# A graph network's two bounded scatters: rows that fell out by a bound now go to rows beyond the nodes

## The chip, the cores and the metric

One core of one Trainium2 chip runs the kernel. The metric is the device time of one execution in microseconds (us); lower is better.

## The reference

50,000 nodes have 128 features each; 25,000 edges, sorted by destination, have a source, a destination, a type of 8 and 128 features. Two relational layers and three graph convolutions are computed for all nodes, each block behind a layer norm and a ReLU and with a residual:

```python
def _rgcn_layer(h, src, dst, et, W, SW, b, activate, residual):
    msg = jnp.einsum('nc,rco->rno', h, W)[et, src]
    out = h @ SW + jax.ops.segment_sum(msg, dst, num_segments=N)
    ...
def _graph_conv(h, edge_fea, src, dst, inv_sqrt_deg, W, b, residual, act):
    agg = jax.ops.segment_sum(h[src] + edge_fea, dst, num_segments=h.shape[0])
    rst = (agg @ W + b) * inv_sqrt_deg
    ...
h = jnp.maximum(_layernorm(x, axis=-1), 0.0)
x = x + _L0_gnn_ref(h, edge_index, edge_type_8, ...)
h = jnp.maximum(_layernorm(x, axis=-1), 0.0)
x = x + _L1_gnn_ref(h, edge_attr_128, src, dst, ...)
```

## The kernel before

The edges are padded to 25,088 and stand in 196 tiles of 128 (TILES, P); a place in them is called a slot. A node that is the destination of an edge has its state in the slot of its last edge; the other nodes' results need no edges and are computed densely. NP = 50,176 is the number of nodes with padding, EP = 25,088 the number of slots. The padded edges all have the node 50,000 as destination.

The stages follow one another, with a barrier between them:

1. `setup` (0 to 18 us) loads the edge lists, computes masks and turns rows of indices into columns: VectorE makes `end_rf`, PE transposes it (when `ready_rows` is set), VectorE casts the columns into `end_idx`, `ends_idx` and others. `link` (L299) is a helper that lets VectorE wait for the instruction that it just issued. `end_rf` (L325) holds, for each slot, its destination node where the slot is the node's last, and the destination plus SKIP (1 << 20) where the next slot has the same destination (`inner` is 1). GpSimd meanwhile fills some constants and stores `row_of_node`, a table in DRAM of one 4-byte row number for each node, with each node's own number (L290 to L293).
2. `dense_and_slots` (18 to 616 us) runs the dense part on SP, PE, VectorE and ScalarE, in 98 groups of 512 nodes. GpSimd alone runs the slot chain beside it: `put` scatters the row number of each slot to `row_of_node[end_idx]` (L643), in 28 groups of 7 tiles; then, when all of these have landed, `get` gathers `row_of_node` at each edge's source (L659) and copies the answer into `state_idx` (L650). A group of `put` waits until the group two before has landed (`slots_put`), since it uses the same half of `id_now` and `row_now`. VectorE computes `slot_idx` from `state_idx` at the end (L534 to L538).
3. `relational(1)` and `relational(2)` (616 to 1636 us): for each tile GpSimd issues two gathers (L774, L776).
4. `conv(3)`, `conv(4)`, `conv(5)` (1636 to 2771 us): for each tile GpSimd gathers the states of the sources (L1096 in conv(3), without a bound; L1100 in the other two, with the bound EP - 1, by which sources that are no slots are left out). In conv(5) it also scatters the result of a tile to `out[end_idx]` (L1106), in turn with the gathers and eight tiles (PUT) behind them. The ring of results has 14 tiles (RING); VectorE writes the result of a tile at L1176 when the scatter of 14 tiles before has landed.

All indirect transfers are issued by GpSimd's instruction stream, in the order of the program; there is no scheduler. The two scatters (L643, L1106) give a bound of NP - 1 on the index and `oob_is_err=False`: a row whose index lies above, by SKIP, is dropped.

## Time and profile before

| | |
|---|---|
| time, median of 3 runs | 2773.72 us (2771.69 to 2777.95) |
| the profiled execution | 2772.83 us; its span 2771.0 us |
| busy | PE 1853.7 us (67%), VectorE 1717.2 (62%), ScalarE 1190.3 (43%), GpSimd 2033.7 (73%) |
| DMA | 413.77 MB, mean 149 GB/s |
| GpSimd's DMA queue | 62784 packets, 85.13 MB, 11.6% of the 16 DMA engines' span |

In the rows an instruction stands with its line (L643), its engine and operation, and out<-in by the program's names. POOL is GpSimd, DVE is VectorE, ACT is ScalarE, SP is SyncE; POOLq is the sequencer of POOL. In brackets stands the idle time of the engine just before an instruction and what ended it; "issue" means that nothing which the profile shows was waited for. For an indirect transfer of POOL the duration is that of POOL's instruction, not of the data on its way.

### The profile page before, as it was taken

The page shows a single profiled execution, that of the slowest core. Times are in us where ns is not written, and L with a number is a line of the kernel's source. Part 1 is how long each engine was busy: PE and PEld are TensorE (multiplying, and loading weights), DVE is VectorE, ACT ScalarE, POOL GpSimd, SP SyncE. Part 2 cuts the span into 40 slices and gives each one's busy share as a digit, 9 for nine tenths or more (in the row PEclk, how much of TensorE's full clock was granted, in tenths as well). Part 3 has the DMA queues.
Part 4 walks back from the last instruction along what each step waited for, and adds up shares of the span by engine and source line. Part 5 has one row for each costly group of instructions (what it writes and reads, how often), then busy time and mean ns, then how long its engine had stood idle before and what let it go on. Part 6 is the DMA issues. An engine that isn't in the chain of part 4 may idle for free. (4 is left out here: it accounts for less than half of the span.)

```text
span 2771.0 us, 48276 instructions
## 1 busy us (share of the span) xinstructions
PE 1853.7 (67%) x9815; PEld 1546.0 (56%) x9815; DVE 1717.2 (62%) x6277; ACT 1190.3 (43%) x3555; POOL 2033.7 (73%) x2086
## 2 busy tenths in 40 slices
PE   5778789208888888799999975565555544434443
PEld 4556677207777777688888865554455532322322
DVE  7778899306666666588888876666566633333332
ACT  5778899301111111477777763343333321101010
POOL 5767677767777777677777757776777767777777
PEclk9999999659999999899999996766666655555555
DMA  8999988313444443344444436666455432222221
GB/s 190 230 254 260 275 288 300 108 29 119 129 132 132 132 126 120 110 144 156 156 144 150 150 128 202 197 202 182 152 158 158 151 96 77 76 80 75 76 81 49
DMA packets 268355, 413.77 MB, mean 149 GB/s; under 512 B 53468, under 2 KB 141186, under 8 KB 268216
## 3 DMA queue, kind: packets, MB, share of 16 engines
q1 hardware_dynamic: 201906, 325.53, 38.2%
q0 software_dynamic: 62784, 85.13, 11.6%
q10 hardware_dynamic: 3526, 1.64, 0.2%
q8 instruction: 41, 0.67, 0.1%
q14 instruction: 98, 0.80, 0.1%
HBM read 249.81 MB, written 180.46 MB: 155 GB/s over the span
## 5 line engine op out<-in xcount | busy, mean ns | idle before, releaser
L1002 PE MATMUL r_y_ps<-w,r_ht_masked 128*128 128x256 f32 x3136 | 753.7, 384 | 0.0
L1211 PE MATMUL c_t_ps<-ident,state 128*128 128x128 f32 x588 | 251.4, 428 | 560.4 <-DMA state<-h_table,slot_idx 435.8
L1002 PEld LDWEIGHTS r_y_ps<-w,r_ht_masked 128*128 128x128 f32 x3136 | 574.4, 193 | 63.5 <-issue 0.2
L1158 DVE TENSOR_TENSOR_SCAN c_agg_t<-joins,c_agg_t,c_t_ps 128x128 f32<-128x128 uint8 x585 | 279.3, 477 | 527.2 <-PE c_t_ps L1213 518.6
L1100 POOL DMA_INDIRECT state<-h_table,slot_idx x392 | 421.2, 1074 | 139.7 <-issue 95.7
L1211 PEld LDWEIGHTS c_t_ps<-ident,state 128*128 128x128 f32 x588 | 113.1, 192 | 650.0 <-DMA state<-h_table,slot_idx 515.6
L1191 ACT ACTIVATE c_shift<-gb,isd_col 128x128 f32<-128x128 f32 x588 | 179.9, 386 | 447.3 <-DVE c_res L1166 438.3
L1220 PE MATMUL c_p_ps<-gw,c_agg_t 128*128 128x128 f32 x1176 | 342.6, 391 | 3.4 <-DVE c_out_h L1176 3.2
L946 ACT ACTIVATE r_odd<-r_y_ps,odd_col 128x128 f32<-128x128 f32 x392 | 143.7, 367 | 422.3 <-PE r_y_ps L1002 419.8
L1220 PEld LDWEIGHTS c_p_ps<-gw,c_agg_t 128*128 128x128 f32 x1176 | 292.2, 305 | 8.7 <-DVE c_agg_t L1158 4.9
L842 DVE SCALAR_TENSOR_TENSOR r_msg<-r_a_ps,join_col,r_msg 128x128 f32<-128x128 f32 x390 | 136.7, 350 | 252.4 <-PE r_a_ps L995 249.7
L1096 POOL DMA_INDIRECT state<-h_table,state_idx x196 | 212.1, 1082 | 81.1 <-issue 42.7
L1106 POOL DMA_INDIRECT result<-c_out_h,end_idx x196 | 213.9, 1091 | 59.9 <-issue 48.3
L643 POOL DMA_INDIRECT row_of_node<-row_now,id_now x196 | 195.8, 999 | 81.9 <-issue 57.6
L659 POOL DMA_INDIRECT row_got<-row_of_node,id_now x196 | 197.5, 1007 | 75.2 <-issue 53.9
L774 POOL DMA_INDIRECT r_src_h<-p_table,r_idx_now x196 | 197.5, 1008 | 73.9 <-issue 46.3
L776 POOL DMA_INDIRECT r_dst_row<-in_x,r_idx_now x196 | 195.0, 995 | 59.7 <-issue 52.1
L774 POOL DMA_INDIRECT r_src_h<-h_table,r_idx_now x196 | 187.3, 956 | 68.5 <-issue 54.9
L776 POOL DMA_INDIRECT r_dst_row<-p_table,r_idx_now x196 | 187.2, 955 | 59.8 <-issue 44.5
L1213 PE MATMUL c_t_ps<-ident,c_edge 128*128 128x128 f32 x588 | 230.9, 393 | 0.0
L1176 DVE SCALAR_TENSOR_TENSOR c_out_h<-c_p_ps,isd_col,c_res 128x128 f32<-128x128 f32 x588 | 193.2, 330 | 0.2
L1011 PE MATMUL r_t_ps<-ident,r_src_h 128*128 128x128 f32 x392 | 114.2, 292 | 106.9 <-DMA r_src_h<-h_table,r_idx_now 60.4
(131 smaller groups left out, 3972.1 us busy)
## 6 DMA issues: line engine op xcount, KB each, us to landing
h_table<-h_ring SPq DMA_DIRECT2D x196, 256.0 KB
c_edge<-in_edge SPq DMA_DIRECT2D x84, 448.0 KB, 3.7
x_ring<-in_x SPq DMA_DIRECT2D x98, 256.0 KB
p_table<-p_out_ring SPq DMA_DIRECT2D x98, 256.0 KB
result<-res_ring SPq DMA_DIRECT2D x98, 256.0 KB
r_pair_bc<-pairs SPq DMA_DIRECT2D x56, 448.0 KB
c_res<-h_table SPq DMA_DIRECT2D x56, 448.0 KB
h_table<-c_out_h SPq DMA_DIRECT2D x56, 448.0 KB
```

The lines of the kernel that those rows point to most:

```text
L643: pool.indirect_dma_start(self.row_of_node[:, :], bass.IndirectOffsetOnAxis(ap=id_now[:, h, k:k + 1], axis=0), row_now[:, h, k:k + 1], Non ...
L659: pool.indirect_dma_start(row_got[:, h, k:k + 1], None, self.row_of_node[:, :], bass.IndirectOffsetOnAxis(ap=id_now[:, h, k:k + 1], axis=0 ...
L774: pool.indirect_dma_start(src_h[:, j, :], None, src_table[:, :], bass.IndirectOffsetOnAxis(ap=idx_now[:, j, 0:1], axis=0)).then_inc(src_go ...
L776: pool.indirect_dma_start(dst_row[:, j, :], None, dst_table[:, :], bass.IndirectOffsetOnAxis(ap=idx_now[:, j, 1:2], axis=0)).then_inc(dst_ ...
L1002: last = nc.tensor.matmul(y_ps[s][:, 0:2 * P], ht_masked[:, (j - Y) % 7, q, :], w[:, 2 * q:2 * q + 2, :].rearrange("c r o -> c (r o)"), st ...
L1096: pool.indirect_dma_start(state[:, n, :], None, source[:, :], bass.IndirectOffsetOnAxis(ap=idx[:, n:n + 1], axis=0)).then_inc(gathered[n % ...
L1100: pool.indirect_dma_start(state[:, n, :], None, source[:, :], bass.IndirectOffsetOnAxis(ap=idx[:, n:n + 1], axis=0), bounds_check=EP - 1, ...
L1106: pool.indirect_dma_start(self.out[:, :], bass.IndirectOffsetOnAxis(ap=self.end_idx[:, n:n + 1], axis=0), out_h[:, n % RING, :], None, bou ...
L1158: nc.vector.tensor_tensor_scan(along(agg_t[:, s, :], n), along(self.joins[:, n * P:(n + 1) * P], n), along(t_ps[s][:, 0:P], n), agg_t[:, p ...
L1211: nc.tensor.matmul(t_ps[s][:, 0:P], state[:, n, :], self.ident[:, :], start=True, stop=False, is_transpose=True)
L1213: nc.tensor.matmul(t_ps[s][:, 0:P], edge[:, r, :], self.ident[:, :], start=False, stop=True, is_transpose=True).then_inc(t_done, 1)
L1220: nc.tensor.matmul(p_ps[s][:, 0:P], agg_t[:, s, :], w[:, :], start=True, stop=True).then_inc(p_done, 1)
```

## The change

Both scatters lose their bound. `row_of_node` gets EP more rows, and so does the result (the host takes the first 50,000 rows, as before). The index of a slot that used to be dropped is now NP plus the slot's own number, so that each such row goes to a row of its own beyond the nodes. For this GpSimd fills `spare_i` with NP plus the slot number ahead of its other work in `setup`, and VectorE computes `end_rf` as inner * (spare - dst) + dst, in four instructions in place of one. The gathers are not touched.

```diff
-        self.row_of_node = dram("row_of_node", [NP, 1], I32)
+        self.row_of_node = dram("row_of_node", [NP + EP, 1], I32)
...
             def _(pool):
+
+                pool.iota(spare_i[:, :, :], pattern=[[HALF * P, 2], [1, P]], base=NP, channel_multiplier=P).then_inc(spare_set, 1)
                 pool.memset(self.ident[:, :], 0.0).then_inc(ident_set, 1)
...
-                pool.dma_start(self.row_of_node.rearrange("(p j) a -> p (j a)", p=P), node_ids[:, :]).then_inc(ids_stored, 16)
+                pool.dma_start(self.row_of_node[0:NP, :].rearrange("(p j) a -> p (j a)", p=P), node_ids[:, :]).then_inc(ids_stored, 16)
...
-                nc.vector.scalar_tensor_tensor(out=end_rf[:, :, :], in0=inner[:, :, :], scalar=SKIP, in1=dst_rf[:, :, :],
-                                               op0=ALU.mult, op1=ALU.add).then_inc(ready_rows, 1)
+                v.wait_ge(spare_set, 1)
+                link(nc.vector.tensor_copy(spare_f[:, :, :], spare_i[:, :, :]))
+                link(nc.vector.tensor_tensor(spare_f[:, :, :], spare_f[:, :, :], dst_rf[:, :, :], ALU.subtract))
+                link(nc.vector.tensor_tensor(beyond[:, :, :], inner[:, :, :], spare_f[:, :, :], ALU.mult))
+                nc.vector.tensor_tensor(end_rf[:, :, :], beyond[:, :, :], dst_rf[:, :, :], ALU.add).then_inc(ready_rows, 1)
...
                         pool.indirect_dma_start(self.row_of_node[:, :], bass.IndirectOffsetOnAxis(ap=id_now[:, h, k:k + 1], axis=0),
-                                                row_now[:, h, k:k + 1], None, bounds_check=NP - 1, oob_is_err=False).then_inc(slots_put[h], 16)
+                                                row_now[:, h, k:k + 1], None).then_inc(slots_put[h], 16)
...
                     pool.indirect_dma_start(self.out[:, :], bass.IndirectOffsetOnAxis(ap=self.end_idx[:, n:n + 1], axis=0),
-                                            out_h[:, n % RING, :], None, bounds_check=NP - 1,
-                                            oob_is_err=False).then_inc(scattered[n % RING], 16)
+                                            out_h[:, n % RING, :], None).then_inc(scattered[n % RING], 16)
...
-    out = nc.dram_tensor("result", [NP, P], F32, kind="ExternalOutput").ap()
+    out = nc.dram_tensor("result", [NP + EP, P], F32, kind="ExternalOutput").ap()
```

On VectorE the change stands in `setup`, ahead of the row that PE waits for (`end_rf`). Before:

```order
L321 TENSOR_TENSOR inner<-dst_rf,next_rf 98x256
L322 COPY firsts<-dst_qf 128x128
L323 TENSOR_TENSOR same_q<-dst_qf,prev_qf 128x196
L325 SCALAR_TENSOR_TENSOR end_rf<-inner,dst_rf 98x256
L328 SCALAR_TENSOR_TENSOR count_q<-same_q,ones_q 128x196
```

Changed:

```order
L326 TENSOR_TENSOR inner<-dst_rf,next_rf 98x256
L327 COPY firsts<-dst_qf 128x128
L328 TENSOR_TENSOR same_q<-dst_qf,prev_qf 128x196
L331 CAST spare_f<-spare_i 98x256
L332 TENSOR_TENSOR spare_f<-spare_f,dst_rf 98x256
L333 TENSOR_TENSOR beyond<-inner,spare_f 98x256
L334 TENSOR_TENSOR end_rf<-beyond,dst_rf 98x256
L336 SCALAR_TENSOR_TENSOR count_q<-same_q,ones_q 128x196
```

One row became four, and the scan `count_q` with all that follows it stands behind them.

On GpSimd the change stands at the start of `setup` and, by the shape of the target, at the scatters. Changed, the start and the first group of `put`:

```order
L275 IOTA spare_i 98x256
L276 MEMSET ident 128x128
L277 MEMSET eps 128x1
L278 MEMSET ones 128x128
...
L646 COPY id_now<-end_idx 128x7
L647 COPY row_now<-slot_row 128x7
L651 DMA row_of_node<-row_now,id_now 75264x1 x7
```

The IOTA is new ahead of the MEMSETs; the put's rows are the ones of before (L638, L639, L643) with a target of 75,264 rows in place of 50,176. Of GpSimd's instructions that only write a register, 224 fewer stand in the program: one for each scatter in its text (28 in the text of `put`, part of it a loop, and 196 in conv(5)).

## Rows read from the trace of the kernel before

**Rows 1.** Busy time by stretch: length, then PE, PEld, DVE, ACT, POOL, PEclk, DMA, GB/s.

```profile
18.00:306.00 288.00, 214.82 (x1392) 174.72 (x1393) 220.41 (x1142) 230.12 (x588) 205.75 (x252) 0.96 1.02 235
...
316.00:512.00 196.00, 165.65 (x1106) 134.59 (x1106) 181.24 (x899) 184.19 (x480) 142.30 (x164) 0.97 0.83 297
512.00:608.00 96.00, 0.00 (x0) 0.00 (x0) 0.30 (x2) 2.90 (x8) 68.08 (x87) 0.50 0.04 9
...
2229.00:2769.00 540.00, 216.49 (x784) 160.11 (x784) 169.97 (x420) 59.41 (x194) 416.22 (x392) 0.50 0.26 76
```

**Rows 2.** Who waited for whom: total us, times, longest; DVE from 500 us, POOL throughout.

```profile
DVE is_slot L534 <- POOL state_idx L650: 97.0, 1, 97.0
...
POOL r_src_h L774 <- issue: 101.2, 332, 0.3
POOL row_of_node L643 <- issue: 57.6, 164, 7.8
```

**Rows 3.** The same of POOL from 2240 us on, the last convolution.

```profile
POOL result L1106 <- issue: 48.3, 158, 0.3
POOL state L1100 <- issue: 47.9, 157, 0.3
```

**Rows 4.** POOL's indirect transfers by line and stretch: ns min/median/max, first and last start.

```profile
L643 POOL DMA_INDIRECT row_of_node<-row_now,id_now x196: 967/972/1375, 19.3 to 304.9; - x196
...
L659 POOL DMA_INDIRECT row_got<-row_of_node,id_now x196: 951/955/1523, 316.2 to 604.6; - x196
...
L774 POOL DMA_INDIRECT r_src_h<-h_table,r_idx_now x196: 951/955/1022, 616.8 to 1108.2; - x196
...
L1096 POOL DMA_INDIRECT state<-h_table,state_idx x196: 951/955/1882, 1658.3 to 1929.0; - x196
...
L1100 POOL DMA_INDIRECT state<-h_table,slot_idx x194: 1003/1007/1748, 1944.2 to 2228.9; - x194
...
L1100 POOL DMA_INDIRECT state<-h_table,slot_idx x188: 1003/1032/1035, 2240.0 to 2752.0; - x188
...
L1106 POOL DMA_INDIRECT result<-c_out_h,end_idx x188: 1002/1012/1700, 2241.3 to 2753.3; - x188
...
L1106 POOL DMA_INDIRECT result<-c_out_h,end_idx x8: 969/972/987, 2754.6 to 2763.6; - x8
```

**Rows 5.** POOL in order of time: start, duration, engine, line; idle before it.

```profile
28.01 0.20 POOL L638 COPY id_now<-end_idx 128x7 int32<-128x7 int32 x1
29.16 0.98 POOL L643 DMA_INDIRECT row_of_node<-row_now,id_now  x1 [0.82 <-POOL row_now L639]
...
37.79 0.20 POOL L638 COPY id_now<-end_idx 128x7 int32 x1
...
315.23 0.19 POOL L655 COPY id_now<-ends_idx 128x7 int32<-128x7 int32 x1 [9.35 <-DMA row_of_node<-row_now,id_now]
...
325.77 0.96 POOL L659 DMA_INDIRECT row_got<-row_of_node,id_now  x1 [0.75 <-POOL id_now L655]
```

**Rows 6.** The setup in order of time, DVE and one row of POOL.

```profile
2.72 0.45 POOL L290 IOTA node_ids<- 128x392 int32 x1
...
7.92 0.29 DVE L311 CAST dst_rf<-dst_r 98x256 f32<-98x256 int32 x1
...
10.54 0.42 DVE L321 TENSOR_TENSOR inner<-dst_rf,next_rf 98x256 f32<-98x256 f32 x1
...
11.01 0.36 DVE L323 TENSOR_TENSOR same_q<-dst_qf,prev_qf 128x196 f32<-128x196 f32 x1
...
11.40 0.43 DVE L325 SCALAR_TENSOR_TENSOR end_rf<-inner,dst_rf 98x256 f32<-98x256 f32 x1
...
17.00 0.28 DVE L357 TENSOR_TENSOR sw<-sw,ident 128x128 f32<-128x128 f32 x1
```

**Rows 7.** POOL's DMA queue (packets, MB, share), and the last scatters' landing.

```profile
q0 software_dynamic: 62784, 85.13, 11.6%
...
DMA to landing us min/median/max: 2.2/2.2/2.2
```

More of the change, by code:

```diff
@@ L192, in setup @@
             joins_r = sb("joins_r", [HALF, 2, P], U8)
+            spare_i = sb("spare_i", [HALF, 2, P], I32)
+            spare_f = sb("spare_f", [HALF, 2, P])
+            beyond = sb("beyond", [HALF, 2, P])
             pair_r = sb("pair_r", [HALF, 2, R // 2, P], U8)
@@ L214, in setup @@
             dst_loaded, edges_loaded, weights_loaded = sem("dst_loaded"), sem("edges_loaded"), sem("weights_loaded")
-            ident_set, ready_rows, cols_done = sem("ident_set"), sem("ready_rows"), sem("cols_done")
+            ident_set, ready_rows, cols_done, spare_set = sem("ident_set"), sem("ready_rows"), sem("cols_done"), sem("spare_set")
             dve = sem("setup_dve")
```

## The prediction

> **What bounds the kernel now.** I read the busy time by stage first, then who waits for whom, then single lines of POOL. The stretches [rows 1] show two stages in which the other engines don't set the pace. From 316 to 512 us PE, DVE and ACT are all busy. From 512 to 608 us they have nothing to do, DMA is at 0.04, and POOL alone works on. That is the tail of the dense stage's slot chain (196 scatters on L643, then 196 gathers on L659). VectorE waited 97.0 us for its last copy [rows 2]. So what POOL saves on L643 between 18 and 306 us ends the stage earlier, with some 97 us of cover before the dense work would end last. The other stage is the last convolution, 2229 to 2769 us: POOL is busy 416 of 540 us, PE 216, DVE 170, and the rest of POOL's time is a gap of 0.3 us ahead of each of its 392 transfers. No wait of POOL there is longer than 0.3 us [rows 3]: a row "issue" is the gap itself. So each nanosecond of a POOL transfer there is on the path too. Together 392 scatters lie on paths that end last, and both of their lines change.
>
> **The prices.** The third view takes single lines [rows 4]. An unbounded gather takes 955 ns in the median, with 4-byte rows (L659) as with 512-byte rows (L1096). A bounded gather alone takes 1007 ns (L1100 in the second convolution, the first of its two rows). The bound is the only thing in which L1096 and L1100 differ, so it costs a gather 52 ns. A bounded scatter takes 972 ns, with 4-byte rows (L643) and with 512-byte rows when it runs alone (the last eight of L1106). In the last convolution a gather and a scatter alternate: the gather takes 1032 ns and the scatter 1012 ns, so each change of kind costs something, 25 + 40 = 65 ns a pair. The long ones (up to 1700 ns) are single, and I leave them as they are. An unbounded scatter stands in no row. Dropping as such costs no POOL time: 87 of the last tile's 128 rows are dropped (25,088 slots hold 25,000 edges, and 87 of the 88 padded rows are not the last of their node), and the last eight scatters, this one among them, all lie between 969 and 987 ns. What can be saved is the bound, not the rows.
>
> **Part by part.**
>
> *The bound on L643 and L1106.* From above the saving is the 52 ns that it costs a gather, which would put a scatter at 919 ns, below any indirect transfer in the trace. From below it is nothing, since the scatter with its bound is already 35 ns under the gather with one; a loss is the rival below. The nearest row to an unbounded scatter is the unbounded gather's 955 ns, 17 ns under the bounded scatter; the nearest to the bound alone is the gather's 52 ns. I take 26 ns, half of the latter and between the two. L643: 196 x 0.026 = 5.1 us. L1106: 196 x 0.026 = 5.1 us, if changing kind still costs 65 ns.
>
> The profiler's end of such an instruction, says the Trainium skill (Perfetto Trace Analysis, "DMA Instruction — SWDGE (GPSIMD)"), is when the last of two cores has written its descriptors. By that rule a shorter test on one core changes nothing where the other ends last, and the sum would be that of the first rival; no row here tells the two cores apart.
>
> *The register write for the bound.* The sequencer does one ahead of each bounded transfer. Most run ahead and cost nothing: the longest gap of kind "issue" is 0.3 us with it (L1100, L1106) [rows 3] and without (L774) [rows 2]. The first of a group of seven comes behind a wait, and there the gap is 0.82 us in the puts against 0.75 us in the gets [rows 5]. 28 groups x 0.07 = 2.0 us saved. Bounds: nothing, if the copy ahead makes the difference, and 2.0.
>
> *Setup.* One SCALAR_TENSOR_TENSOR becomes a CAST and three TENSOR_TENSORs, each of the first three waited for. The row ahead ends at 11.37 and the old one starts at 11.40 us, so a link costs 0.03 us [rows 6]. A CAST of this shape takes 0.29 us (L311), a TENSOR_TENSOR 0.42 us (L321): (0.29 + 0.03) + 2 x (0.42 + 0.03) = 1.22 us until the last of the four starts where the one stood, and the next instruction follows a start as before. Everything behind it on DVE moves by this much: the counts, the columns that PE transposes when ready_rows is set, SP's three stores, and L357, DVE's last, which ends at 17.28 us ahead of the barrier. So +1.2 us on the path. Bounds: 1.2, or 0.7 if the three overlap by half.
>
> The new wait on spare_set holds nobody: POOL makes this IOTA first, even its last one (L290) ends at 3.17 us today, and DVE comes to the wait at 11.4 us. Behind it stand DVE's whole chain, PE's transposes and SP's stores, which is why it has to be early. The IOTA delays POOL's setup by some 0.45 us (L290, a larger one), its plain transfer into row_of_node included; that transfer has until the barrier behind L357, some 13 us. Without that cover it would cost 0.45 us.
>
> *The rows that are now written.* Counting the reference's destinations, 5,401 of 25,088 rows were dropped (19,686 nodes have an edge, and one padded row is kept). POOL's queue shows 62,784 packets [rows 7], 32 for each of 1,960 indirect transfers and 64 more, so a dropped row took no packet away from its transfer. In the puts 5,401 x 4 B = 22 KB are added. In the last convolution 5,401 x 512 B = 2.8 MB are added to a stage that moves 76 GB/s at a DMA share of 0.26 [rows 1], and a scatter lands 2.2 us after its issue [rows 7] while its buffer is wanted again 14 tiles (some 37 us) later. I cost this at nothing; without cover, 2.8 MB at the 297 GB/s of the 316 to 512 us stretch are 9 us.
>
> *What is late next.* In the puts POOL waits at each group for the landing of the group two before. The last put landed 9.35 us after its end, and a group takes 9.78 us (28.01 to 37.79) [rows 5]. A group shortened by 7 x 0.026 + 0.07 = 0.25 us still leaves 0.18 us, so the gain passes; at the full 52 ns the margin is just gone. In the last convolution the other engines are less than half busy, and a scatter is issued eight tiles behind its gather, so nothing else comes forward.
>
> **Sum:** -5.1 - 5.1 - 2.0 + 1.2 = -11.0 us. The profiled execution took 2772.83 us (span 2771.0), which gives 2761.8; it lies 0.9 us under the median of the three runs, 2773.72. I forecast **2762 us**, 0.4% faster. About 0.2% (5.5 us) is what a measurement of this kernel can tell from no change. At 52 ns the sum is -20.4 - 2.0 + 1.2 = -21.2, or 2752.
>
> **Rivals.**
>
> *The bound costs a scatter nothing.* Then only 1.2 - 2.0 = -0.8 us is left: 2772 us. For it: 972 ns is only 17 over the unbounded gather's 955, which may be a floor that both kinds share; even then 392 x 0.017 = 6.7 us more are saved, 2765. Against it: the one clean pair of rows shows 52 ns. Up to 12 ns a scatter (392 x 0.012 + 0.8 = 5.5 us) the result is no change. Chance 0.24.
>
> *Changing kind costs more.* Bounded gathers now alternate with unbounded scatters, which differ in direction and in the bound. If the 65 ns a pair comes from going over to another path in POOL's program, it may grow. Doubled, 188 pairs x 0.065 = 12.2 us in the last convolution; with nothing saved on the bound that is 12.2 - 0.8 = +11.4, or 2784 us. It decides from 0.034 us a pair on (6.3 us over 188 pairs, with nothing saved), and from 0.088 us with my 26 ns. For it: the 25 and 40 ns are there, on every pair. Against it: L774 alternates with a gather of another table and takes 955 ns as well [rows 4], so the cost is tied to direction, which stays as it is. Chance 0.09.
>
> *Puts land later.* If the rows beyond the nodes made each put land 1 us later, 26 groups would wait 1 - 0.43 = 0.57 us each, 15 us: with nothing saved 2787 us. For it: DMA is at its limit in this stretch (1.02), and the margin is 0.43 us. Against it: 22 KB in no more packets. Chance 0.04.
>
> That the scatters keep their bound after all is excluded: the register writes are gone from POOL's program with it.
>
> **How the numbers follow.** The forecast's own case, a saving between 12 and 52 ns a scatter, has 0.63, and spans 2752 to 2767 us. Faster by over 0.2%: 0.63. Within 0.2%: 0.24. Slower: 0.09 + 0.04 = 0.13. The range reaches from 2751 (the full 52 ns, with a microsecond off) to 2775 us (the first rival, with the 2 to 3 us by which runs differ); what is left out is most of the slower cases and a little below.
>
> **What would show it.** Right: the median of the two scatter lines falls, to about 946 ns alone and 986 ns between gathers; the bounded gather stays at 1007 and 1032; the slot chain's last copy comes some 6 us earlier (7.1 - 1.2); the last convolution is some 5 us shorter; the register writes of both lines are gone and POOL's gap stays at 0.3. Wrong: scatter medians unchanged (first rival), gathers over 1032 ns in the last convolution (second), idle time ahead of the puts' copies named as a wait for row_of_node (third). One stall of 7.8 us ahead of a single put, of which the profile names no cause, stands in the profiled execution [rows 2]; a profile without it shows a stage that much shorter for no reason of the change.

## The result, and the profile after

| | before | after |
|---|---|---|
| time, median of 5 runs each | 2773.69 us (2771.69 to 2777.95) | 2786.38 us (2779.11 to 2787.74) |
| the profiled execution (span) | 2772.83 us (2771.0) | 2787.08 us (2785.2) |

The ratio is 1.0038, with a 95% interval of 1.0025 to 1.0050: **the changed kernel is slower**, by about 10.5 us. The forecast was 2762 us with a range of 2751 to 2775.

After the change the lines are L651 (put, before L643), L646 and L647 (its copies, L638 and L639), L667 (get, L659), L663 (its copy, L655), L658 (its last copy, L650), L1104 (unbounded gather, L1096), L1108 (bounded gather, L1100), L1114 (the result's scatter, L1106).

The indirect transfers of the changed kernel: nanoseconds min/median/max, first and last start.

```profile
L651 POOL DMA_INDIRECT row_of_node<-row_now,id_now x196: 965/969/1562, 19.4 to 307.1; - x196
...
L667 POOL DMA_INDIRECT row_got<-row_of_node,id_now x196: 951/956/1528, 321.3 to 612.9; - x196
...
L1104 POOL DMA_INDIRECT state<-h_table,state_idx x196: 951/955/1844, 1667.9 to 1941.6; - x196
...
L1108 POOL DMA_INDIRECT state<-h_table,slot_idx x191: 1003/1032/1796, 2249.4 to 2766.2; - x191
...
L1114 POOL DMA_INDIRECT result<-c_out_h,end_idx x188: 997/1012/1767, 2255.4 to 2767.5; - x188
...
L1114 POOL DMA_INDIRECT result<-c_out_h,end_idx x9: 965/970/1012, 2767.5 to 2777.8; - x9
```

A put takes 969 ns where it took 972, a scatter of the result 1012 as before [rows 4]: without its bound a scatter is 3 ns shorter or not shorter at all. Three nanoseconds are no more than such medians differ between kernels: in the experiments below the puts without a bound take 969 to 972 ns as long as they stand in their loop, those with one 970 to 979. The gathers are where they were.

Who waited for whom in the changed kernel, VectorE and then POOL: total us, times, longest.

```profile
DVE is_slot L542 <- POOL state_idx L658: 84.7, 1, 84.7
...
POOL row_of_node L651 <- issue: 57.9, 162, 8.7
POOL row_of_node L651 <- POOL row_now L647: 21.3, 28, 0.8
...
POOL id_now L663 <- DMA row_of_node<-row_now,id_now: 12.2, 1, 12.2
...
POOL id_now L646 <- DMA row_of_node<-row_now,id_now: 3.7, 5, 1.5
```

The last row is the one that the prediction had named as the mark of its third rival: copies of a put that wait for `row_of_node`. In the profile of before, no copy of a put waited for a landing. The last put now lands 12.2 us after its end, where it took 9.35 us [rows 5].

POOL in order of time in the changed kernel: start, duration, line, and in brackets the idle time before.

```profile
28.09 0.21 POOL L646 COPY id_now<-end_idx 128x7 int32<-128x7 int32 x1
...
29.18 0.99 POOL L651 DMA_INDIRECT row_of_node<-row_now,id_now  x1 [0.76 <-POOL row_now L647]
...
37.83 0.20 POOL L646 COPY id_now<-end_idx 128x7 int32 x1
...
320.29 0.19 POOL L663 COPY id_now<-ends_idx 128x7 int32<-128x7 int32 x1 [12.18 <-DMA row_of_node<-row_now,id_now]
...
615.69 0.19 POOL L658 COPY state_idx<-row_got 128x7 int32<-128x7 int32 x1 [1.68 <-DMA row_got<-row_of_node,id_now]
```

A group of puts that waits for nothing takes 9.74 us (28.09 to 37.83) where it took 9.78, and the gap ahead of its first put is 0.76 us where it was 0.82 [rows 5]. The chain's last copy starts at 615.69 us; in the kernel before it started at 607.48. This 8.2 us is read off the two timelines in four parts: the first copy starts 0.2 us later, the puts take 2.1 us longer, the last landing 2.8, the gets 3.2.

Busy time by stretch in the changed kernel: length, then PE, PEld, DVE, ACT, POOL, PEclk, DMA, GB/s.

```profile
18.00:306.00 288.00, 207.73 (x1260) 166.97 (x1260) 200.43 (x1037) 207.33 (x528) 203.24 (x251) 0.92 1.03 217
316.00:512.00 196.00, 174.13 (x1171) 142.38 (x1170) 181.57 (x915) 189.11 (x491) 139.61 (x159) 0.97 0.86 301
512.00:608.00 96.00, 11.73 (x73) 8.83 (x71) 18.76 (x85) 17.45 (x47) 69.27 (x88) 0.59 0.17 58
2243.00:2783.00 540.00, 216.56 (x784) 160.60 (x784) 169.82 (x420) 59.31 (x194) 416.42 (x392) 0.50 0.27 81
```

Beside the puts (18 to 306 us) the dense work went on with 217 GB/s where it had 235 [rows 1], at the same DMA share. It has work left after 512 us, where PE had none, and VectorE begins to wait for the chain some 20 us later (615.7 - 84.7 = 531.0 us, before 607.5 - 97.0 = 510.5). These are single profiles: e12 below, whose puts are those of before, moves 225 GB/s from 20 to 300 us, where before has 237 and the change 220, and VectorE's wait begins there at 519 us. The last convolution is as long as it was: POOL's 416 us in 540, and from its first gather to its last scatter 535.0 us after 534.7, although 2.7 MB more are written (87.87 MB in POOL's queue, before 85.13 [rows 7]).

The setup of the changed kernel, VectorE.

```profile
10.34 0.29 DVE L331 CAST spare_f<-spare_i 98x256 f32<-98x256 int32 x1
10.66 0.43 DVE L332 TENSOR_TENSOR spare_f<-spare_f,dst_rf 98x256 f32<-98x256 f32 x1
11.13 0.42 DVE L333 TENSOR_TENSOR beyond<-inner,spare_f 98x256 f32<-98x256 f32 x1
11.59 0.42 DVE L334 TENSOR_TENSOR end_rf<-beyond,dst_rf 98x256 f32<-98x256 f32 x1
...
17.18 0.28 DVE L365 TENSOR_TENSOR sw<-sw,ident 128x128 f32<-128x128 f32 x1
```

From the first of the four to the last it is 11.59 - 10.34 = 1.25 us. In this execution VectorE came there about 1 us earlier than in the one before (10.34, where the old row started at 11.40 [rows 6]), so the end of the setup moved by 0.2 us only.

The chain thus holds 8.2 of the 14.2 us between the two spans. The other 6.0 us are in stages whose code is the same: 1.5 us in the second relational layer, 3.0 in the first convolution, 1.3 in the second. The first convolution took 284.9 us here and 281.9 before; in the profiles of the kernels below that leave its code as it is it took between 277.2 and 284.3 us, so I give no cause to these.

### The profile page after: what moved, and what is told of

Read it like the earlier page. It is cut to its first block and busy times, and to the rows that moved or that the text cites. A ratio compares the mean times of both kernels' runs of the same rounds, so it can differ in the third digit from the quotient of the medians.

```text
span 2785.2 us, 47889 instructions
## 1 busy us (share of the span) xinstructions
PE 1867.7 (67%) x9815; PEld 1560.6 (56%) x9815; DVE 1719.7 (62%) x6280; ACT 1191.1 (43%) x3555; POOL 2043.0 (73%) x2087
## 3 DMA queue, kind: packets, MB, share of 16 engines
q0 software_dynamic: 62784, 87.87, 11.7%
## 5 line engine op out<-in xcount | busy, mean ns | idle before, releaser
L1108 POOL DMA_INDIRECT state<-h_table,slot_idx x392 | 422.9, 1079 | 139.4 <-issue 99.7
L1104 POOL DMA_INDIRECT state<-h_table,state_idx x196 | 215.1, 1098 | 81.0 <-issue 44.2
L1114 POOL DMA_INDIRECT result<-c_out_h,end_idx x196 | 214.0, 1092 | 59.9 <-issue 47.1
L667 POOL DMA_INDIRECT row_got<-row_of_node,id_now x196 | 199.6, 1018 | 75.2 <-issue 53.3
L651 POOL DMA_INDIRECT row_of_node<-row_now,id_now x196 | 194.9, 994 | 81.0 <-issue 57.9
## 6 DMA issues: line engine op xcount, KB each, us to landing
h_table<-h_ring SPq DMA_DIRECT2D x196, 256.0 KB, 10.5
```

The costliest lines, as they stand in the source:

```text
L651: pool.indirect_dma_start(self.row_of_node[:, :], bass.IndirectOffsetOnAxis(ap=id_now[:, h, k:k + 1], axis=0), row_now[:, h, k:k + 1], Non ...
L667: pool.indirect_dma_start(row_got[:, h, k:k + 1], None, self.row_of_node[:, :], bass.IndirectOffsetOnAxis(ap=id_now[:, h, k:k + 1], axis=0 ...
L1104: pool.indirect_dma_start(state[:, n, :], None, source[:, :], bass.IndirectOffsetOnAxis(ap=idx[:, n:n + 1], axis=0)).then_inc(gathered[n % ...
L1108: pool.indirect_dma_start(state[:, n, :], None, source[:, :], bass.IndirectOffsetOnAxis(ap=idx[:, n:n + 1], axis=0), bounds_check=EP - 1, ...
L1114: pool.indirect_dma_start(self.out[:, :], bass.IndirectOffsetOnAxis(ap=self.end_idx[:, n:n + 1], axis=0), out_h[:, n % RING, :], None).the ...
```

## The experiments

Theories held against each other at the start: **T**, the bound is not what a scatter's time consists of (the first rival), and **W**, the rows that are now written make the puts land later (the third). Rivals to W were that the larger tensors lie worse in memory, and that the loss lies in the last convolution. Each profile below is of one execution; every ratio is against the kernel before, timed on the same chip.

**First: which scatter, and the bound or the rows.** e1 gives both scatters of the changed kernel their bound back (rows dropped again, setup and sizes as changed), e2 the put alone, e3 the last convolution alone.

```diff
-  row_now[:, h, k:k + 1], None).then_inc(slots_put[h], 16)
+  row_now[:, h, k:k + 1], None, bounds_check=NP - 1, oob_is_err=False).then_inc(slots_put[h], 16)
...
-  out_h[:, n % RING, :], None).then_inc(scattered[n % RING], 16)
+  out_h[:, n % RING, :], None, bounds_check=NP - 1, oob_is_err=False).then_inc(scattered[n % RING], 16)
```

> The changed kernel with the bound NP - 1 put back on both scatters: the new index row, the longer setup and the larger tables stay, and the rows beyond the nodes are dropped again. Theory W (a dropped row that is really written to row_of_node makes the puts land later and slows the dense stage's transfers): the 1.2 us of setup alone is left, 2773 to 2777 us; the last put lands 9 to 10 us after its end and the dense work ends near 510 us. Rival L (the larger tables lie elsewhere in DRAM, and the second relational layer and the two convolutions behind it, 1.5 + 3.0 + 1.3 us longer in the changed profile, pay for it): 2779 to 2783 us, with the same three stages longer than before.

> The changed kernel with the bound NP - 1 put back on the puts (L643's scatter) alone; the last convolution's scatter stays unbounded and writes its 5,401 rows. Theory W: as with both bounds, 2773 to 2778 us, the last convolution at 535 us as before. Theory C (the 2.8 MB that the last convolution now writes cost time): 2780 us or more, with the last convolution longer. Rival L: 2779 to 2783 us.

> The changed kernel with the bound NP - 1 put back on the last convolution's scatter alone; the puts write all their rows. Theory W: all of the loss stays, 2783 to 2788 us, the last put lands 11 us or more after its end and the dense work ends near 530 us. Theory C: back to 2775 us.

e4 keeps all rows written and brings back only the test, with a bound that drops nothing:

```diff
+  bounds_check=NP + EP - 1, oob_is_err=False
```

> The changed kernel with a bound of NP + EP - 1 on both scatters: POOL tests each index and writes the register, and every row is still written. If the rows written are what costs (theory W), the time is the changed kernel's or up to 2 us more (28 groups with 0.82 us ahead of the first put in place of 0.76): 2784 to 2790 us, with scatters at 972 and 1012 ns. If taking the test away cost something (rival: the unbounded transfer is handled otherwise by POOL and lands later), 2773 to 2778 us.

Measured: e1 1.0010 (1.0001 to 1.0020), e2 1.0008 (0.9998 to 1.0018), e3 1.0030 (1.0019 to 1.0040), e4 1.0034 (1.0021 to 1.0047). On that chip the kernel before took 2779.41 us, 5.7 us more than in the result, so the expected times have to be read as ratios to it. The put of e4, with its test:

```profile
L651 POOL DMA_INDIRECT row_of_node<-row_now,id_now x196: 967/970/1432, 19.6 to 308.8; - x196
```

The gaps ahead of the first put of each of its 28 groups:

```profile
POOL row_of_node L651 <- POOL row_now L647: 23.1, 28, 0.9
```

The loss goes with the put's rows: dropping them again (e2) takes it away, to within what the setup costs (1.25 us are 0.0005), dropping those of the last convolution (e3) does not. It does not go with the test: e4 has it and is as slow as the change, and its put takes 970 ns against 969 without a test. T and W held.

**Second: why 22 KB should cost 8 us.** e5 spreads the spare rows: rows of one put lie 784 bytes apart, where those of a tile lay within 512 bytes.

```diff
-  pool.iota(spare_i[:, :, :], pattern=[[HALF * P, 2], [1, P]], base=NP, channel_multiplier=P)
+  pool.iota(spare_i[:, :, :], pattern=[[HALF, 2], [TILES, P]], base=NP, channel_multiplier=1)
```

> The changed kernel with the rows beyond the nodes in another order: slot f of tile t goes to NP + 196 f + t in place of NP + 128 t + f, so that the dropped rows of one tile no longer lie side by side in row_of_node but 784 bytes apart. Theory W1 (each 4-byte row written to DRAM has its price, wherever it lies): as the changed kernel, 0.25 to 0.45% over before, last copy of the slot chain near 616 us. Rival W2 (writes of one transfer to neighbouring bytes get into each other's way): back to 0.05 to 0.15% over before, last copy near 610 us.

e6 is the kernel before with a bound of 0 on its puts: none but a row with index 0 is written. Its output lacks what flows along edges from nodes that are destinations, and nearly all gathers of the last two convolutions are dropped as well.

```diff
-  row_now[:, h, k:k + 1], None, bounds_check=NP - 1, oob_is_err=False)
+  row_now[:, h, k:k + 1], None, bounds_check=0, oob_is_err=False)
```

> The kernel before with a bound of 0 on the puts: all their rows are dropped, so row_of_node keeps each node's own number and the output lacks what flows through the slots; the work after the slot chain is the same in kind. Theory W1: the price goes by the rows that are written, 5,401 of them cost about 7 us, so without the other 19,687 the dense work moves at 290 GB/s or more in the stretch of the puts, the last put lands under 7 us after its end, and the stage ends 10 us or more earlier, less what POOL's own pace (1.27 us a put) keeps: 2755 to 2768 us against 2774 for before. Rival W2: the rows of the nodes are no burden, 2770 us or more. The scatter's own duration stays at 972 ns in both.

e7 is the kernel before with nothing but the larger `row_of_node` and result.

> The kernel before with nothing changed but the sizes of row_of_node and of the result (EP more rows each). Theory W: no change, within 0.1%. Rival L (where the tables lie in DRAM): 0.1% or more over before, as with both bounds put back. The difference to that run is the price of the longer setup, 1.2 us by the profile.

e8 writes the slot chain of the kernel before out: no loop and no copies, the transfers read and write `end_idx`, `slot_row`, `ends_idx` and `state_idx` themselves, and groups still wait for the landing two groups back.

```diff
-  pool.tensor_copy(id_now[:, h, :], self.end_idx[:, bass.ds(g * U, U)])
...
+  for g in range(G):
+      h = g % 2
+      wait_for(pool, slots_put[h], 16 * U * (g // 2))
+      for n in range(g * U, g * U + U):
+          pool.indirect_dma_start(self.row_of_node[:, :], bass.IndirectOffsetOnAxis(ap=self.end_idx[:, n:n + 1], axis=0),
+                                  self.slot_row[:, n:n + 1], None, bounds_check=NP - 1, oob_is_err=False).then_inc(slots_put[h], 16)
```

> The kernel before with the slot chain written out tile by tile: the 392 transfers take their indices straight from end_idx, ends_idx and slot_row and gather into state_idx, so the copies of each group of seven and the wait for them go (28 x 1.1 us in the puts, 28 x 1.3 us in the gets); the puts still drop by the bound and a group still waits for the landing of the group two before. If POOL's chain is what ends this stage, it gets shorter by 40 to 65 us, down to the end of the dense work near 510 to 530 us at the most: 2705 to 2735 us. If the landing of the puts (9 us) sets the pace of a group in place of its 8.9 us of issue, the gain stays near the lower figure. Rival: the dense work gets slower by the same amount as POOL writes faster, and little is gained.

Measured: e5 1.0001 (0.9989 to 1.0013), e6 0.9924 (0.9911 to 0.9937), e7 0.9990 (0.9981 to 1.0000), e8 0.9761 (0.9747 to 0.9775). The sizes cost nothing that shows (e7). With the same number of rows written, only elsewhere, the loss is gone (e5), and in its waits the landing is shorter than before the change:

```profile
POOL id_now L663 <- DMA row_of_node<-row_now,id_now: 6.3, 1, 6.3
...
POOL id_now L646 <- DMA row_of_node<-row_now,id_now: 1.0, 1, 1.0
```

So what costs is not a row that is written but one written near others of the same transfer: the spare rows of a tile, 28 in the mean, lie within 512 bytes. e6 shows that the nodes' own rows, which lie close together in `row_of_node` as the destinations are sorted (some 100 of a put within about 1 KB), cost more than the spare ones do: without them the landing is 2.8 us and the dense work moves 295 GB/s. This is what W1 expected of e6, and its alternative, that the nodes' rows are no burden, fell; e5 is the run that speaks against W1.

e6 also shows what the register write costs. With a bound of 0 its trace has no such write of POOL's sequencer ahead of the puts, while the kernel before and e4 have 196, and the gaps ahead of the 28 first puts are as short as in the change:

```profile
POOL row_of_node L643 <- POOL row_now L639: 21.4, 28, 0.8
```

e8's chain ends some 56 us earlier (the first relational gather starts at 560.7 us in place of 616.8 [rows 4]), and the dense work moves 237 GB/s as before, so the rival to e8 fell. The span is 65.2 us shorter; the other 9 us are in later stages, whose gathers take 11 ns less although their code is the same (944 ns in place of 955).

**Third: the nodes' own rows.** e9 is the kernel before, with node n at row (n mod 128) x 392 + n/128 of `row_of_node`; `put_idx` and `get_idx` are computed in setup.

```diff
-  pool.iota(node_ids[:, :], pattern=[[1, NP // P]], base=0, channel_multiplier=NP // P)
+  pool.iota(node_ids[:, :], pattern=[[P, NP // P]], base=0, channel_multiplier=1)
...
+  nc.vector.tensor_scalar(lane_i[i][:, :], ids, P - 1, None, ALU.bitwise_and)
+  nc.vector.tensor_scalar(col_i[i][:, :], ids, 7, None, ALU.arith_shift_right)
...
-  pool.tensor_copy(id_now[:, h, :], self.end_idx[:, bass.ds(g * U, U)])
+  pool.tensor_copy(id_now[:, h, :], self.put_idx[:, bass.ds(g * U, U)])
```

> The kernel before, only with row_of_node's rows in another order: node n at row (n mod 128) x 392 + n/128, so that the nodes of one put lie 1568 bytes apart where they lay side by side. 8 more instructions of VectorE in setup (2 to 3 us). Theory neighbouring bytes: what made the puts land late is that the 4-byte rows of one transfer lie side by side, and the nodes' own rows do so in the kernel before as well. Then the last put lands in 3 to 6 us in place of 9.35, the dense work moves 260 to 300 GB/s during the puts in place of 217 to 247, it ends at 450 to 490 us in place of some 510, the gets have less beside them at their end, and the slot chain ends some 8 to 12 us earlier (without the longest stalls of gets and puts): 2764 to 2770 us, ratio 0.996 to 0.9985. Rival, only the spare rows have such a price, or any row has it wherever it lies: landing 9 us, dense end 510 us, time 2 to 3 us longer by the setup, ratio 1.001.

e10 is this order with the chain written out as in e8; e11 the change with the chain written out (edits as above); e12 the kernel before with `bounds_check=NP + EP - 1` on the gather of L1096.

> The written-out slot chain (0.9761) and the other order of rows together. Neighbouring bytes: the puts' waits (8.2 us in 12 waits) are nearly gone and the last landing falls from 5.79 to some 3 us, so the chain ends some 10 us earlier, less 2 to 3 us of setup: ratio 0.973 to 0.975. Rival, the order does nothing: waits 8 us, landing 6 us, ratio 0.977.

> The written-out slot chain with the change's targets: spare rows side by side beyond the nodes, no bound on the two scatters. Theory that the landing is what is slowed: groups of puts now follow one another faster than they land, so the puts' waits grow from 8.2 us to 30 us or more and the chain's end moves with them: ratio 0.982 to 1.0. Rival, the loss of the change lies only in the dense work that ends later and makes the last gets slow: the dense work ends at some 527 us, before the chain (551 us), so that nothing is lost: ratio 0.975 to 0.977.

> The kernel before with a bound that drops nothing (NP + EP - 1) on the third stage's gather, the first convolution's (L1096), which has none. If the test costs a gather its 52 ns, these 196 gathers go from 955 to 1007 ns and the stage is some 10 us longer; if it is the rows left out that cost a gather 52 ns, they stay at 955 ns, and the difference that the prediction halved was never one of the test.

Measured: e9 0.9973 (0.9960 to 0.9986), as the theory of neighbouring bytes had it, at 293 GB/s and with a landing of 3.6 us:

```profile
POOL id_now L669 <- DMA row_of_node<-row_now,id_now: 3.6, 1, 3.6
```

"Side by side" has to be read with care here. Counted from the reference's destinations, 3,834 pairs of rows in one put still touch in e9 (nodes n and n + 128; in the kernel before it is 7,682 pairs), and about a fifth of its rows touch a row of the put before. Neither shows a cost; what is gone is the crowd of some 100 rows in about 1 KB.

e10 0.9754 (0.9739 to 0.9769), not told apart from e8: where the expected 10 us went is in the groups of the puts (busy time, mean ns; idle time before them), of e8 and then of e10.

```profile
L639 POOL DMA_INDIRECT row_of_node<-slot_row,end_idx x196 | 194.8, 994 | 85.3 <-issue 63.3 <-POOLq L117 13.8 <-DMA row_of_node<-slot_row,end_idx 8.2
```

```profile
L653 POOL DMA_INDIRECT row_of_node<-slot_row,put_idx x196 | 205.2, 1047 | 77.1 <-issue 61.3 <-POOLq L117 15.5 <-DMA row_of_node<-slot_row,put_idx 0.3
```

The waits fell from 8.2 to 0.3 us as expected, but the puts themselves take 205.2 us in place of 194.8, with the same median of 972 ns: single ones are longer beside dense work that moves 294 GB/s (237 in e8). In the loop this is smaller: 193.5 to 198.6 us in the kernels with 220 to 242 GB/s, 197.8 to 200.0 in those with 288 to 295. e11 0.9780 (0.9766 to 0.9795), between its two expectations. Its waits:

```profile
POOL state_idx L655 <- DMA row_of_node<-slot_row,end_idx: 13.1, 1, 13.1
POOL row_of_node L647 <- DMA row_of_node<-slot_row,end_idx: 5.8, 9, 1.0
```

The puts' waits did not grow to 30 us, they were 5.8 (8.2 in e8), so this part of the expectation fell; the last landing is 13.1 us (5.8 in e8). Its chain ends 8.6 us later than e8's: 7.3 us of this are the landing and 1.5 the later start of the first put (19.5 us, 18.0 in e8), and the dense work ended 32.9 us ahead of the chain. The two ratios' intervals overlap, so between e8 and e11 only the profiles show a loss.

e12, the gather with a test that drops nothing:

```profile
L1096 POOL DMA_INDIRECT state<-h_table,state_idx x196: 1003/1007/1902, 1665.3 to 1945.6; - x196
```

955 ns became 1007 [rows 4], and the stage took 291.2 us in place of 281.9. The 52 ns are the test's, as the prediction had read them; a scatter just does not pay them.

**Last: all rows apart, and how near is near.** e13 is the change with all 75,264 rows of `row_of_node` in the other order (row n at (n mod 128) x 588 + n/128), nodes and spare rows alike: no row is dropped, and of the rows of one put only nodes n and n + 128 still lie side by side.

```diff
+  pool.iota(node_ids[:, :], pattern=[[P, (NP + EP) // P]], base=0, channel_multiplier=1)
+  nc.vector.scalar_tensor_tensor(out=self.put_idx[:, :], in0=lane_i[0][:, :], scalar=float((NP + EP) // P), in1=col_i[0][:, :],
+                                 op0=ALU.mult, op1=ALU.add)
```

> The change (no bound on either scatter, all rows written), with all 75264 rows of row_of_node in another order: row n at (n mod 128) x 588 + n/128, nodes and spare rows alike, so that neighbours lie 2352 bytes apart. Some 6 more instructions of VectorE in setup. Theory neighbouring bytes: what a put costs depends on how its rows lie, not on how many are written. Then it does as the kernel before in the other order (0.9973): landing some 3.6 us, no waits of the puts' copies for row_of_node, 275 to 302 GB/s during the puts, slot chain end some 600 us, ratio 0.996 to 0.9985. Rival, each row written costs by itself as well: landing 5 us or more, under 270 GB/s, and the ratio 0.999 to 1.002, as far above 0.9973 as the change was above the kernel before.

Measured: 0.9968 (0.9958 to 0.9979), the loss turned into a gain. Its waits, VectorE's and POOL's:

```profile
DVE is_slot L553 <- POOL state_idx L669: 139.8, 1, 139.8
...
POOL id_now L674 <- DMA row_of_node<-row_now,id_now: 3.6, 1, 3.6
```

No copy of a put waits, the last put lands in 3.6 us, and the dense work is done 139.8 us ahead of the chain, where it was 84.7. The rival (each row written costs by itself) fell: 128 written rows to a put cost no more here than some 100 in e9.

e14, e16 and e15 are e9 with 8, 16 and 32 neighbouring nodes left side by side (n mod 32, 16 and 8 in place of n mod 128).

> The kernel before with node n at row (n mod 32) x 1568 + n/32: the 256 or so neighbouring nodes that a put covers lie in 32 places 6272 bytes apart, with 8 nodes in 32 bytes at each (the other order of e9 has 128 places with 2 nodes in 8 bytes). If only rows in the same few bytes hinder each other and a handful does little: landing 3 to 5 us and over 280 GB/s, as e9. If 8 in 32 bytes are already as bad as side by side: landing 8 to 10 us and 225 to 242 GB/s from 20 to 300 us.

> As e14 and e15, with node n at row (n mod 16) x 3136 + n/16: 16 places 12.5 KB apart, 16 nodes in 64 bytes at each. If the step lies at some size of up to 64 bytes that is written at a time, and 32 bytes is under it: landing 8 us or more and 225 to 242 GB/s from 20 to 300 us, as e15. If it lies above 64 bytes: landing 3 to 4 us and over 280 GB/s, as e14. If it is gradual: in between, 4 to 8 us and 242 to 280 GB/s.

> The same with node n at row (n mod 8) x 6272 + n/8: 8 places 25 KB apart, with 32 nodes in 128 bytes at each. By the theory of neighbouring bytes this is nearer to the kernel before: landing 6 to 10 us and 225 to 270 GB/s. If it is the spread over the whole table that helps (far places), it is as e9: landing 3.6 us and 290 GB/s.

e17 is e13 with the chain written out.

> The written-out chain, no bound on either scatter, all rows written, and all 75264 rows in the other order of e13. Theory: how many rows are written does not matter once they lie apart, and the written-out puts without a bound take 958 ns (e11) where those with one took 972 (e8, e10): 196 x 0.014 = 2.7 us less than e10's 0.9754, so 0.974 to 0.9755, landing 4 to 5 us. Rival, writing costs once the puts follow each other faster: landing over 8 us and ratio 0.977 or more, as e11.

Measured: e17 0.9766 (0.9750 to 0.9781), its put at 958 ns as expected and the landing at 3.2 us; the ratio is not told apart from e8 and e10, so the 2.7 us that the bound should give there are not shown (its setup is also longer: the first put starts at 21.1 us, in e10 at 19.7). Of e8, e10 and e17, the fastest three, none is shown to be ahead of the others.

The traffic between 20 and 300 us: packets, MB, and share of the 16 DMA engines' time of the queue that carries the dense work. Before the change:

```profile
DMA packets 42202, 66.29 MB, mean 237 GB/s; under 512 B 10011, under 2 KB 10011, under 8 KB 42172
...
q1 hardware_dynamic: 36184, 65.88, 100.4%
```

The changed kernel:

```profile
DMA packets 39595, 61.53 MB, mean 220 GB/s; under 512 B 9721, under 2 KB 9721, under 8 KB 39567
...
q1 hardware_dynamic: 33579, 61.14, 101.8%
q0 software_dynamic: 5988, 0.11, 2.1%
```

e9, the kernel before with its nodes apart:

```profile
q1 hardware_dynamic: 44737, 81.48, 86.1%
```

e13, all rows written and apart:

```profile
DMA packets 51022, 82.24 MB, mean 294 GB/s; under 512 B 11062, under 2 KB 11062, under 8 KB 50987
...
q1 hardware_dynamic: 44906, 81.79, 86.3%
q0 software_dynamic: 6081, 0.11, 1.6%
```

e14 (8 nodes in 32 bytes), e16 (16 in 64) and e15 (32 in 128):

```profile
q1 hardware_dynamic: 44839, 81.66, 87.9%
```

```profile
q1 hardware_dynamic: 44081, 80.29, 95.6%
```

```profile
q1 hardware_dynamic: 35635, 64.90, 100.8%
```

A packet of the dense work takes 1.004 x 16 x 280 / 36,184 = 0.124 us before, 0.136 us in the changed kernel, 0.086 us in e9 and e13, and 0.088, 0.097 and 0.127 us in e14, e16 and e15. POOL's packets are as many in all and take about 2% of the time; it is the others' packets that they make slow. Between 16 nodes in 64 bytes and 32 in 128 the landing goes from 4.1 to 8.8 us (about 0.4 of the nodes are written, 19,686 of 50,000, so that is some 6 and 13 rows). The 100 rows of a put lie in 32, 16 and 8 places in these three kernels, so the rows to a place and the number of places change together; which of the two counts, no run separates.

All looped kernels side by side, by one profile each: the last put's landing, what the puts' copies waited for landings (us, times), the longest single stall of a put, GB/s from 20 to 300 us, and the start of the chain's last copy.

| kernel | ratio | landing | waits | stall | GB/s | last copy |
|---|---|---|---|---|---|---|
| before | | 9.4 | none | 7.8 | 237 | 607.5 |
| the change | 1.0038 | 12.2 | 3.7, 5 | 8.7 | 220 | 615.7 |
| e1 both bounds back | 1.0010 | 8.8 | 2.6, 3 | 5.6 | 225 | 610.2 |
| e2 put's bound back | 1.0008 | 10.6 | 1.3, 3 | 6.0 | 235 | 610.8 |
| e3 other bound back | 1.0030 | 13.8 | 3.0, 5 | 8.0 | 223 | 616.0 |
| e4 test without drop | 1.0034 | 11.1 | 3.9, 3 | 7.9 | 222 | 616.0 |
| e5 spare rows apart | 1.0001 | 6.3 | 1.0, 1 | 6.8 | 222 | 607.0 |
| e6 no rows written | 0.9924 | 2.8 | none | 2.2 | 295 | 597.0 |
| e7 sizes alone | 0.9990 | 7.6 | 1.4, 2 | 6.7 | 242 | 606.8 |
| e9 nodes apart | 0.9973 | 3.6 | none | 2.3 | 293 | 600.2 |
| e12 gather's test | one run | 9.7 | 1.7, 2 | 6.2 | 225 | 611.2 |
| e13 all apart | 0.9968 | 3.6 | none | 3.0 | 294 | 597.5 |
| e14 8 nodes | one run | 3.4 | none | 3.3 | 293 | 600.4 |
| e16 16 nodes | one run | 4.1 | none | 3.2 | 288 | 597.5 |
| e15 32 nodes | one run | 8.8 | 2.6, 1 | 6.2 | 233 | 614.4 |

The kernels that write all rows with the spare rows close together (the change, e3, e4) have the landings over 11 us and the last copies at 616; those that drop them and leave the nodes as they were (before, e1, e2, e7, e12) lie at 7.6 to 10.6 and 607 to 611. From the first copy of the chain to its last it is 597.2 to 597.6 us in the first three, 589.4 to 593.0 in the other five, and 588.6 in e5. The waits, the stall and the GB/s do not part the two groups as well: e1 and e12 drop the rows and have 225 GB/s. e15's setup is some 2.5 us longer than before's.

## Why the prediction was wrong, step by step

- **"The rows that are now written ... I cost this at nothing": the step that failed.** It counted bytes and packets, 22 KB and no packet more, and both counts hold. What mattered was in neither: the rows of a transfer lie close together. The slot chain ends 8.2 us later than before. Against the one profile of before, there are 3.7 us of waits for landings, 2.8 us more at the last landing, 0.9 more in the longest stall, and 3.2 more in the gets; how the loss divides among these is not shown, as waits of 1.3 to 2.6 us stand in e1, e2, e7 and e12 too, and gets took 291.4 to 295.6 us in the kernels that drop the rows and leave the nodes as they were (295.4 here). That the written rows cause the loss, and by where they lie, is shown by e2 (the rows dropped again), e4 (the test alone does not bring the time back) and e5 (the same rows apart); e13 adds that with all rows apart writing them costs nothing that shows. For the 512-byte rows of the last convolution the step was right: that stage is 0.3 us longer, and e3, which drops them again, changes nothing that shows.
- **"The bound on L643 and L1106", 26 ns a scatter, -10.2 us: mis-sized.** It measured 3 ns on L643 (0.6 us), which is within the spread between kernels, and nothing on L1106. The row that it was taken from was read rightly, the 52 ns are the test's (e12); carrying half of them over from gathers to scatters was the error. The first rival had this. By the rule of the Trainium skill (Perfetto Trace Analysis, "DMA Instruction — SWDGE (GPSIMD)"), where the end is that of the last of two cores, a shorter test may show nothing; a scatter of unchanged length agrees with it, but no run here sees the two cores. In the written-out chain the puts differ by 14 ns (972 in e8 and e10 with a bound, 958 in e11 and e17 without). In these four kernels every gather, too, is 10 to 11 ns shorter than in the kernel before, bounded or not (944 for 955, 997 for 1007), and so is the put without a bound; only the bounded put stays where it was. Why is not known.
- **"The register write for the bound", -2.0 us: right.** The gaps ahead of the 28 first puts sum to 21.3 us; in the kernel before they sum to 23.2. e4, which has the write again, is back at 23.1, and e6, which has a bound but no write, is at 21.4, so it is the write and not the test.
- **"Setup", +1.2 us: right in size,** 1.25 us from the first of the four to the last. On the path it shows less clearly: the chain's first copy starts 0.2 us later here and 0.3 to 1.0 us later in e1 to e5.
- **"What is late next": the place was right.** The margin of 0.43 us between landing and group was the one that gave way, for another reason than a shorter group. The third rival named this wait and its mark in the profile; it got 0.04, by the argument "22 KB in no more packets", and its price was too high (15 us for 1 us later in each of 26 groups; five groups waited, 3.7 us in all, and two or three groups did in e1, e2, e7 and e12 as well).
- **"87 of the last tile's 128 rows are dropped":** 99 are, by the reference's destinations, as 12 slots ahead of the padding are dropped too. The conclusion from that row stands.
- **Changing kind costs more (the second rival):** no. The bounded gather stays at 1032 ns between unbounded scatters.
- **"DMA is at its limit in this stretch (1.02)" was read wrongly.** The share was full because packets were slow, not because of what they moved: with rows apart the same queue moved 81.79 MB at 86.3% where it had moved 65.88 MB at 100.4%.

Without the crowded rows the sum by what was measured is -0.6 - 1.9 + 1.25 = -1.3 us; e5, which takes only the spare rows apart, came to 1.0001 (0.9989 to 1.0013), which is no change, as the first rival had it.

Open: what in the memory or its path makes neighbouring rows slow. The Trainium skill (DMA: Bandwidth & Descriptors, "Specifications") states that a transfer of under 512 bytes is done as a read and a modified write; rows that share such a piece might then have to follow one another, which would fit e5, e9 and e13. In e14 and e16, though, some 3 and 6 rows of a put share a place of 32 and 64 bytes and the landing is still 3.4 and 4.1 us, so it is not sharing as such, and no run here shows the mechanism. The stall of one put at about 190 us (8.7 us here, 2.2 to 3.3 with rows apart) has still no releaser in the profile; it shrinks with the same cure. And in e5 the landing was short while the dense work moved no more than in the change (222 and 220 GB/s). As e1 and e12 move 225 without these rows, it is not shown that the spare rows slow the dense work at all; that the nodes' rows do, e6 and e9 show.

## What to carry to other kernels

A scatter of small rows is priced by where its rows lie, not by their bytes: some 100 rows of 4 bytes to a put, within about 1 KB, slowed the core's other transfers (0.124 us a packet against 0.086 in e9, where neighbouring nodes lie 1568 bytes apart), and 128 rows to a put, spread over the whole table, cost nothing that shows (e13). Before a full DMA share is taken for a limit of bandwidth, divide time by packets and compare with another stretch. And a price measured on one kind of instruction (the gather's test) is at best a bound for another kind, not an estimate.

## What the runs showed of the hardware that was not expected

- A bound costs a gather 52 ns whether or not it drops (955 to 1007 ns, e12). On a put in the loop no cost stands out: 969 to 972 ns without a bound (the change, e3, e5, e13), 970 to 972 with one (979 in e15).
- In the kernels with the chain written out all gathers are 10 to 11 ns shorter, in stages with the same code as well (955 to 944 ns); the put without a bound is too (969 to 958), the put with one is not (972).
- Writes of 4 bytes, 128 to a transfer: landing 12.2 us with the spare rows of a tile within 512 bytes, 6.3 with these apart, 3.6 with all apart, 2.8 with none written. With 16 neighbouring nodes in 64 bytes (some 6 of them written) it is 4.1 us, with 32 in 128 bytes (some 13) 8.8, each in one profile.
- 5,401 rows of 512 bytes more in the last convolution cost nothing that can be measured, 5,401 rows of 4 bytes in the puts, those of a tile within 512 bytes, cost about 8 us.
